# Attention values in four 64x64 array tiles instead of two 128x64 ones

### What is the reference?

```python
q, k, v = heads(einsum('btc,oc->bto', x, w_attn))
attn = softmax(where(causal, rope(q) @ rope(k).T / sqrt(32), -inf))
y = attn @ v
y = y + gating * softmax(q @ ak.T / sqrt(1024)) @ av
x = x0 + einsum('btc,oc->bto', y, w_proj)
```

### What was edited?

Each matmul of the values is split into two that contract over 64 rows each: the one for the even head goes to bY as before, the one for the odd head to the bank of K (of V in the last unit), which is free by then, with start=True. ACT copies bY, and DVE then adds the bank of the odd heads to that copy in SBUF. TensorE starts no new projection of K until that addition has been done.

```diff
--- before.py
+++ after.py
@@ -515,6 +515,7 @@
         akbd_set = sem("a_akbd_set")
         avbd_set = sem("a_avbd_set")
         y_mm = sem("a_y_mm")
+        y_even = sem("a_y_even")
         y_copied = sem("a_y_copied")
         y_out = sem("a_y_out")
         NCONST, NCLEAR, NFCONST = 10, 5, 3
@@ -586,6 +587,10 @@
             made = [k for k in range(i + 1) if (k in WF_DVE) == (i in WF_DVE)]
             return (wf_lo_dve if i in WF_DVE else wf_lo_pool), len(made)
 
+        def odd_heads(m):
+
+            return bK if m < NG * NU - 1 else bV
+
         @block.sync
         def _(sp):
             mix_sync(sp)
@@ -790,13 +795,18 @@
                 pe.matmul(bY[:], avbd[:], aT[:], start=True, stop=True)
                 pe.wait_ge(vbd_set, m + 1)
                 pe.wait_ge(pT_copied, 2 * m + 2)
+                if m < NG * NU - 1:
+                    pe.wait_ge(turned[K_], m + 2)
                 for s in range(UP):
                     for b in range(2):
                         for hp in range(2):
-                            mm = pe.matmul(bY[2 * HD * hp:2 * HD * (hp + 1), (2 * s + b) * NC:(2 * s + b + 1) * NC],
-                                           vbd[:, s, b, hp, :], pT[hp][:, s, NC * b:NC * b + NC],
-                                           start=False, stop=True, skip_group_check=True)
-                mm.then_inc(y_mm, 1)
+                            for h, dst in enumerate((bY, odd_heads(m))):
+                                rows = slice(NC * h, NC * (h + 1))
+                                mm = pe.matmul(dst[2 * HD * hp:2 * HD * (hp + 1), (2 * s + b) * NC:(2 * s + b + 1) * NC],
+                                               vbd[rows, s, b, hp, :], pT[hp][rows, s, NC * b:NC * b + NC],
+                                               start=(h == 1), stop=True, skip_group_check=True)
+                                if s == UP - 1 and b == 1 and hp == 1:
+                                    mm.then_inc(y_mm, 1)
 
             def turn_adapter(g):
                 pe.wait_ge(akv_copied, g + 1)
@@ -844,6 +854,7 @@
                     attend_scores(n - 1, groups)
                     turn_values(n - 1)
                 wait(pe, turned[K_], n)
+                wait(pe, y_copied, n - 1)
                 project_qkv(K_, bK, g, u)
                 wait(pe, turned[Q_], n)
                 project_qkv(Q_, bQ, g, u)
@@ -923,6 +934,7 @@
             turn_values(m)
             pe.wait_ge(turned[Q_], NG * NU)
             pe.wait_ge(turned[K_], NG * NU)
+            pe.wait_ge(y_copied, NG * NU - 1)
             pe.wait_ge(wp_lo_pool, PL)
             pe.wait_ge(wp_lo_dve, KC - PL)
             project_out(0, 0, KC)
@@ -984,16 +996,16 @@
 
             def attend_copies(m):
                 act.wait_ge(a_tr, m + 1)
-                wait(act, y_mm, m)
+                wait(act, y_mm, 2 * m)
                 act.activation(aT[:], bS[0][:], ACT.Copy).then_inc(aT_copied, 1)
                 for t, src in ((0, bPT), (1, bS[1])):
                     act.wait_ge(p_tr, 2 * m + t + 1)
                     act.activation(pT[t][:].rearrange("p s q -> p (s q)"), src[:], ACT.Copy).then_inc(pT_copied, 1)
 
             def y_copy(m):
-                act.wait_ge(y_mm, m + 1)
+                act.wait_ge(y_mm, 2 * m + 2)
                 wait(act, y_out, 16 * m)
-                act.activation(ysb[:], bY[:], ACT.Copy).then_inc(y_copied, 1)
+                act.activation(ysb[:], bY[:], ACT.Copy).then_inc(y_even, 1)
 
             def wproj_hi(c0, c1):
                 for c in range(c0, c1):
@@ -1066,7 +1078,7 @@
                 if att:
                     y_copy(n - 1)
                 act.wait_ge(v_tr, n + 1)
-                wait(act, y_mm, n)
+                wait(act, y_mm, 2 * n)
                 for b in range(2):
                     for h in range(2):
                         cp = act.activation(
@@ -1190,6 +1202,10 @@
                 dve.tensor_tensor(aprob[:, :, AR:2 * AR], flat, aprob[:, :, 0:AR].bitcast(F32), ALU.subtract
                                   ).then_inc(aprobs, 1)
 
+            def add_odd_heads(m):
+                dve.wait_ge(y_even, m + 1)
+                dve.tensor_tensor(ysb[:], odd_heads(m)[:], ysb[:], ALU.add).then_inc(y_copied, 1)
+
             def wproj_lo(c0, c1):
                 for c in range(c0, c1):
                     dve.wait_ge(mm_done[V_], NU * NG - 1)
@@ -1284,6 +1300,8 @@
 
             def unit_step(g, u):
                 n = NU * g + u
+                if n >= 2:
+                    add_odd_heads(n - 2)
                 if not first(g, u):
                     attend_softmax(n - 1)
                 rotate(K_, bK, kr, n, ((kbd_set, n),), n)
@@ -1302,7 +1320,7 @@
                     dve.wait_ge(avs_set, g + 1)
                     dve.tensor_scalar(avh[:], avs[:], alow[:, 0:1], None, ALU.mult).then_inc(avh_set, 1)
                     dve.wait_ge(avh_set, g + 1)
-                    wait(dve, y_mm, n)
+                    wait(dve, y_mm, 2 * n)
                     dve.tensor_tensor(avbd[:], avs[:], avh[:].bitcast(F32), ALU.subtract).then_inc(avbd_set, 1)
                 if last(g) and u == NU - 1:
                     wproj_lo(KC - 1, KC)
@@ -1310,9 +1328,11 @@
 
             for n in range(NG * NU):
                 unit_step(n // NU, n % NU)
+            add_odd_heads(NG * NU - 2)
             attend_softmax(NG * NU - 1)
             wffn_lo(WF_DVE[0])
             residual(0)
+            add_odd_heads(NG * NU - 1)
             split_y(1)
             wffn_lo(WF_DVE[1])
             dve.wait_ge(fconsts, 16 * NFCONST)
```

### Where does the old version spend its time?

How to read it: one execution, slowest core, us unless ns; L and a number is a source line. 1 busy time by engine, 2 the same in 40 slices (tenths; PEclk the granted TensorE clock), 3 DMA queues, 4 the chain that set the end, 5 groups by cost and what they waited for, 6 DMA issues and landing times.

```text
span 1237.5 us, 20492 instructions
## 1 busy us (share of the span) xinstructions
PE 1205.6 (97%) x8452; PEld 1051.5 (85%) x8452; DVE 735.4 (59%) x1447; ACT 384.2 (31%) x699; POOL 104.7 (8%) x52
## 2 busy tenths in 40 slices
PE   7799999999999999999999998899999999999998
PEld 5788888888888888888888877799999999999997
DVE  5966857767677777768678679433333333334332
ACT  4434443543435344343435355200000001111000
POOL 2600000000000000000000042200000011100001
PEclk9999999999999999999999998899999999999999
DMA  6311001001001001011010414623222222222221
GB/s 223 117 39 56 23 12 67 10 18 60 19 10 63 16 10 69 10 28 51 10 69 10 154 42 139 190 95 112 100 86 85 86 86 102 86 86 86 103 74 45
DMA packets 52761, 84.82 MB, mean 69 GB/s; under 512 B 5546, under 2 KB 38846, under 8 KB 51518
## 3 DMA queue, kind: packets, MB, share of 16 engines
q1 hardware_dynamic: 52670, 83.52, 19.8%
HBM read 58.33 MB, written 25.17 MB: 67 GB/s over the span
## 4 chain that ended last, share of the span: by engine, by line
PE 89%; DVE 6%; ACT 1%; DMA 1%; issue 1%; SPq 1%; DVEq 0%; ACTq 0%
PE psum L813 39%; PE psum L893 16%; PE psum L866 13%; PE psum L878 5%; PE psum L796 3%; PE psum L765 3%; PE psum L782 2%; PE psum L913 2%; DVE m_z L339 1%; PE psum L820 1%; DVE z L274 1%; PE psum L757 1%; PE psum L775 1%; PE psum L829 1%; DVE a_prob L1172 1%
## 5 line engine op out<-in xcount | busy, mean ns | idle before, releaser
L813 PE MATMUL psum<-z,w_hi 128*128 128x512 f32 x1536 | 482.4, 395 | 5.1 <-DVE w_lo L325 2.7
L813 PEld LDWEIGHTS psum<-z,w_hi 128*128 128x128 f32 x1536 | 284.2, 189 | 61.6 <-DVE w_lo L325 3.1
L813 PE MATMUL psum<-z,w_lo 128*128 128x512 f32 x768 | 300.4, 391 | 0.0
L813 PEld LDWEIGHTS psum<-z,w_lo 128*128 128x128 f32 x768 | 144.7, 188 | 31.3
L1037 ACT ACTIVATE a_kbd<-a_kr 32x512 f32<-32x512 f32 x128 | 80.6, 630 | 234.1 <-DVE a_kr L1140 233.0
L1154 DVE TENSOR_TENSOR a_prob<-psum,a_mask 128x512 f32<-128x512 f32 x64 | 44.0, 687 | 103.7 <-PE psum L765 103.7
L893 PE MATMUL psum<-f_wfhi,f_chi 128*128 128x388 f32 (+1 forms) x384 | 93.8, 339 | 1.5 <-DVE f_osb L1279 1.5
L893 PE MATMUL psum<-f_wfhi,f_clo 128*128 128x388 f32 (+1 forms) x384 | 93.6, 338 | 0.0
L893 PE MATMUL psum<-f_wflo,f_chi 128*128 128x388 f32 (+1 forms) x384 | 93.5, 338 | 0.0
L866 PE MATMUL psum<-f_wphi,f_yhi 128*128 128x512 f32 x256 | 81.8, 401 | 0.6 <-DVE f_ylo L1208 0.6
L1247 DVE COPY f_lg<-psum 128x8 f32<-128x8 f32 x16 | 2.7, 167 | 132.9 <-PE psum L893 132.9
(11 more groups left out here) (150 smaller groups left out, 1695.7 us busy)
## 6 DMA issues: line engine op xcount, KB each, us to landing
w_st<-in_wqkvT SPq DMA_DIRECT2D x8, 1536.0 KB, 7.1
m_x<-in_x SPq DMA_DIRECT2D x16, 512.0 KB, 4.7
y_scratch<-a_ysb SPq DMA_DIRECT2D x32, 256.0 KB, 2.5
f_yst<-y_scratch SPq DMA_DIRECT2D x16, 512.0 KB, 4.5
f_xt<-in_x SPq DMA_DIRECT2D x16, 512.0 KB, 3.6
x_scratch<-f_x SPq DMA_DIRECT2D x16, 512.0 KB, 2.6
_x<-x_scratch SPq DMA_DIRECT2D x128, 64.0 KB, 2.6
out<-f_osb SPq DMA_DIRECT2D x16, 512.0 KB, 2.6
```

Of the source, the lines that this page charges most:

```text
L813: mm = pe.matmul(dst, w[:, c, x, :], zs, start=(c == 0 and i == 0), stop=(c == KC - 1 and i == 2))
```

### What were the times without the change?

| | us |
|---|---|
| time, median of 2 runs (1237.28 to 1238.39) | 1237.84 |
| time of the profiled execution | 1239.63 |
| span of the profile | 1237.5 |
| PE busy in the span | 1205.6 (97%) |
| DVE busy | 735.4 (59%) |
| ACT busy | 384.2 (31%) |

### What happened to the run time?

The edit cost 0.81% of the run time.

| | before | after |
|---|---|---|
| time, median of 2 runs, us | 1237.84 (1237.28 to 1238.39) | 1247.67 (1246.34 to 1249.0) |
| time of the profiled execution, us | 1239.63 | 1246.34 |
| span of the profile, us | 1237.5 | 1244.6 |
| granted clock over the span | 0.993 | 0.993 |

The change makes the kernel slower by 9.8 us: the ratio is 1.0081, with a 95% interval of 1.0057 to 1.0106. It is inside 2%.

A forecast was written before the change was run, and what follows sets the result against it. The prediction took TensorE as the attention stage's bound: 23 us for the values' passes over 32 units, plus 1 to 2 us for tile shape and tail, nothing for DVE, against 1240 us unchanged, gave 1263 us, range 1242 to 1273.

The forecast's parts named there:

- What bounds the stage: Attention stage: TensorE never pauses, so longer values go straight to the end; ACT and DVE matter only if TensorE waits.
- The price of a pass: Values on TensorE: 64 passes at 28 ns, loading 64 weight columns one after another, 0.71 us more a unit, 23 us.
- The strongest way to the other side: Values: tiles in different row groups load weights simultaneously, a pass takes 17 ns, time stays 1240 us; no separate chance given.
- A further change of tile shape: TensorE in the attention stage: estimated, together with the tail, to add 1 to 2 us.
- DVE's addition fits in: Between values and next K projection: copy and add, 1.29 us, fit into 2.07 us; nothing added to the sum.

### Why was the prediction partly wrong?

**What bounds the stage: right.** The forecast took TensorE as the bound and every added nanosecond of it as added time. An ordinary unit grew by 0.17 us, TensorE's work in it still follows end to end in the chain of waits, and by the 30th unit the kernel was 9.4 us late.

**The price of a pass: wrong, and this step decided the size.** The forecast read the adapter's scores, 28 ns a pass, as the price of loading 64 weight columns, paid one load after another, and multiplied it by 64 passes: 23 us more. In fact the 64 passes, now in four 64x64 tiles, took 1.09 us, 17 ns each, against 1.08 us for the 32 passes before; the split values cost nothing. The number 28 was right for two tiles and was carried over to four. The starts of the passes show rounds of 58 ns with one pass in each tile in use, two passes before and four after. With all even-head matmuls first and the odd-head ones behind them, so that only two tiles of one row group are in use at a time, the same 64 passes took 1.84 us, 29 ns each. With half the moving columns the rounds stayed at 58 ns. The Trainium skill, page "TensorE: Matmul & The Clock Gate", section "The mechanism" of Part 3, says that a weight load overlaps with matmuls in flight only when the row group differs, and puts the starts of packed matmuls about 4 ns apart; what the runs here show of it is the pace, 17 ns a pass with both row groups in use and 29 ns with one, and starts 7 ns apart.

**The strongest way to the other side came true in its mechanism**: with tiles of both row groups in use a pass took 17 ns. The forecast gave it 1240 us. The time was 1247.67 us, so this was not all.

**A further change of tile shape: named, put in with the tail at 1 to 2 us together, and mis-sized.** The forecast had no row for these 1 to 2 us, and no run measures that term as it was put. The change of shape is the main cause of the slower kernel. The 64x64 values are followed by the adapter's scores in 128x64 tiles, which rose from 0.45 to 0.59 us without being touched, and their first pass starts 168 ns after the last round of the values began, instead of 58 ns. An ordinary unit went from 21.08 to 21.25 us; over the 29 steps up to the 30th unit that is about 5.2 of the 9.4 us lost by then. The kernel as a whole lost 9.8 us between the medians and 7.1 us between the two profiles. The control is the kernel before with its scores put ahead of the adapter's: it has one more change of shape a unit and no split, and its unit went to 21.23 us and its time to 1241.3 us. The Trainium skill, page "TensorEngine Tiling (Array Packing)", section "Key Properties", says that changing the tiling mode drains TensorE; the trace agrees, at 0.15 us for one more change in a unit. Taken out of the kernel after by itself, by putting the scores ahead of the adapter's, the change of shape gave back only 0.06 us a unit, since another gap stood behind it, which is told last.

**DVE's addition fits in: right in ordinary units, wrong at the start of a group.** The forecast fitted copy and addition, 1.29 us, into the 2.07 us between values and K's projection. In an ordinary unit that held: in one the addition ended at 430.58 us and K's projection started at 431.14. When the weights of the next four heads come in, DVE first makes the low half of V's weights, 1.23 us, and the addition ended at 407.11 us, K's projection starting at 407.21, half a microsecond late. The row was taken from an ordinary unit. With the odd heads in the bank of Q's projection, which TensorE needs 24 matmuls later, the step at the start of a group fell from 24.45 to 23.94 us and the kernel took 1241.6 us. This is the second cause, 3.8 us over seven groups.

**What the forecast had not thought of.** With the change of shape and the wait both taken out, a unit still took 21.22 us. Four tiles use up instructions twice as fast, and seven waits on semaphores behind the values, passed while the values ran in the kernel before, now left a gap of 132 ns between values and scores; call it the late queue. With these waits issued ahead of the values the gap was 58 ns, the unit 21.08 us, the step at the start of a group 23.77 us, and the kernel took 1235.7 us, 0.9976 of before (0.9966 to 0.9986); what it is faster by comes from the end of the stage and not from the split. So in the units the split itself is free; all of its price there was in what stands next to it. It brings nothing either, as the rounds of the array are as many as before.

### What carries over to other kernels?

Count small matmuls in rounds over the tiles in use, not in passes: splitting 16 matmuls of 128 rows into 32 of 64 rows leaves 16 rounds, so here it neither gained nor cost. Look at the tile shape of what stands before and behind such a block, and order the work so that equal shapes are next to each other; then check that TensorE's waits stand ahead of the block, not behind it. Where an engine gets a new duty that another one waits for, check the unit in which that engine has its rarest, longest work, not the typical one.

### What was unexpected in the hardware?

A round of float32 matmuls with 64 weight columns took 58 ns with 32, 40 or 64 moving columns, with two tiles or with four; with 128 moving columns (the scores) it took 109 ns. The Trainium skill, page "TensorEngine Tiling (Array Packing)", section "Instruction Overhead", says that a matmul of one column takes as long as one of 60; the trace agrees in kind.

Two gaps behind the same block do not add up. Behind the values the change of shape takes 168 ns with the waits ahead of them, and the late queue (the seven waits behind the values) 132 ns where the shape stays; the kernel with both has 168 ns, the longer of the two. So taking out the change of shape returned 0.06 us a unit, putting the waits ahead nothing, and taking out both, with the addition's wait gone too, all 0.17 us.
